# Turned columns of the node stages laid out tile by tile

### What does this kernel compute?

```python
edge_index = jnp.stack([src, dst])
h = jnp.maximum(_layernorm(x, axis=-1), 0.0)
x = x + _L0_gnn_ref(h, edge_index, ...)   # two GAT convolutions, 128 -> 64 -> 128
h = jnp.maximum(_layernorm(x, axis=-1), 0.0)
x = x + _L1_gnn_ref(h, edge_index, ...)   # 8-head attention over edges, Wo, layer norm, 512-wide feed-forward, layer norm
h = jnp.maximum(_layernorm(x, axis=-1), 0.0)
x = x + _L2_gnn_ref(h, edge_weight, src, dst, ...)   # per-node maximum of edge messages, then
#   hidden = relu(z @ W1a + agg @ W1b + b1);  return hidden @ W2 + b2
h = jnp.maximum(_layernorm(x, axis=-1), 0.0)
x = x + _L3_gnn_ref(h, src, dst)          # per-node mean of the gathered rows
```

### What was edited?

Turned columns are now laid out tile by tile: tile s takes the 125 columns from 125 s on, in PSUM, in SBUF and in the arrays of columns in DRAM (`h1_T`, `h2_T`). The accumulator keeps the order of the nodes. Where VectorE combines it with turned columns (`normalise` in the fourth stage, `aggregate` in the fifth), it reads the accumulator with stride four and writes tile by tile. Where TensorE loads accumulator columns as weights (second, third and last stage), `of_tile` stays.

```diff
+    def tile(columns, s):
+        return columns[:, s * NT:(s + 1) * NT]
+    def by_tiles(columns):
+        return columns.rearrange("c (p s) -> c s p", s=WIDE)
+    def tiles(columns):
+        return columns.rearrange("c (s p) -> c s p", s=WIDE)
...
 # first stage
-last = nc.tensor.transpose(of_tile(turned[i % 2], s), y[i % 2][:, s, :], ident[0:NT, 0:NT])
+last = nc.tensor.transpose(tile(turned[i % 2], s), y[i % 2][:, s, :], ident[0:NT, 0:NT])
-last = nc.tensor.matmul(products_of(i % 2)[:, s, :], of_tile(h_T[i % 2], s), W["to_rows"][:], start=True, stop=True)
+last = nc.tensor.matmul(products_of(i % 2)[:, s, :], tile(h_T[i % 2], s), W["to_rows"][:], start=True, stop=True)
 # third stage
-last = nc.tensor.matmul(kv_ps[m][0:NT, s, :], of_tile(h_T[n % 2], 2 * m + s), w_qkv[:, C_IN:QKV], start=True, stop=True)
+last = nc.tensor.matmul(kv_ps[m][0:NT, s, :], tile(h_T[n % 2], 2 * m + s), w_qkv[:, C_IN:QKV], start=True, stop=True)
-last = nc.tensor.matmul(q_ps[0:NT, s, :], of_tile(h_T[n % 2], s), w_qkv[:, 0:C_IN], start=True, stop=True)
+last = nc.tensor.matmul(q_ps[0:NT, s, :], tile(h_T[n % 2], s), w_qkv[:, 0:C_IN], start=True, stop=True)
-last = nc.tensor.transpose(of_tile(h_T_ps, s), y[n % 2][:, s, :], ident[0:NT, 0:NT])
+last = nc.tensor.transpose(tile(h_T_ps, s), y[n % 2][:, s, :], ident[0:NT, 0:NT])
 # fourth stage
-nc.vector.tensor_tensor(conv[n % 2][:], acc[:, 0, cols(n)], acc[:, 1, cols(n)], ALU.mult)
+nc.vector.tensor_tensor(tiles(conv[n % 2][:]), by_tiles(acc[:, 0, cols(n)]), by_tiles(acc[:, 1, cols(n)]), ALU.mult)
-last = nc.tensor.transpose(to[:, s, :], of_tile(columns, s), ident)
+last = nc.tensor.transpose(to[:, s, :], tile(columns, s), ident)
-last = nc.tensor.transpose(of_tile(to, s), rows[:, s, :], ident[0:NT, 0:NT])
+last = nc.tensor.transpose(tile(to, s), rows[:, s, :], ident[0:NT, 0:NT])
-last = nc.tensor.matmul(zs_ps[:, s, :], of_tile(hn_T[n % 2], s), w_src[:], start=True, stop=True)
+last = nc.tensor.matmul(zs_ps[:, s, :], tile(hn_T[n % 2], s), w_src[:], start=True, stop=True)
 # fifth stage
-nc.vector.scalar_tensor_tensor(agg[n % 2][:], dst_ps[n % 2][:, 0:TURN], b_m[:], acc[:, 0, cols(n)], ALU.add, ALU.add
+nc.vector.scalar_tensor_tensor(tiles(agg[n % 2][:]), tiles(dst_ps[n % 2][:, 0:TURN]), b_m[:], by_tiles(acc[:, 0, cols(n)]), ALU.add, ALU.add
-nc.vector.scalar_tensor_tensor(agg[n % 2][:], acc[:, 1, cols(n)], 0.0, agg[n % 2][:], ALU.is_gt, ALU.mult
+nc.vector.scalar_tensor_tensor(tiles(agg[n % 2][:]), by_tiles(acc[:, 1, cols(n)]), 0.0, tiles(agg[n % 2][:]), ALU.is_gt, ALU.mult
-last = nc.tensor.matmul(rows_of(n)[:, s, :], of_tile(hidden[n % 2], s), w_2[:], start=True, stop=True)
+last = nc.tensor.matmul(rows_of(n)[:, s, :], tile(hidden[n % 2], s), w_2[:], start=True, stop=True)
```

More of the change, by code:

```diff
@@ L1881, in normalise @@
                         wait(dve, projected, n - 1)
-                        nc.vector.tensor_tensor(conv[n % 2][:], acc[:, 0, cols(n)], acc[:, 1, cols(n)], ALU.mult).then_inc(conv_ready, 1)
+                        nc.vector.tensor_tensor(tiles(conv[n % 2][:]), by_tiles(acc[:, 0, cols(n)]), by_tiles(acc[:, 1, cols(n)]), ALU.mult).then_inc(conv_ready, 1)
                     nc.vector.memset(eps[:], EPS_LN).then_inc(eps_set, 1)
```

### Where does the old version spend its time?

The page is one execution under the profiler, slowest core; times in us unless marked ns, Lnnn a source line. Parts: engine busy times, 40 slices in busy tenths (PEclk is TensorE's granted clock), DMA queues, the critical chain, the costliest instruction groups (busy, mean ns, idle before and its releaser), DMA issues. The chain is left out here.

```text
span 13290.4 us, 156644 instructions
## 1 busy us (share of the span) xinstructions
PE 7621.4 (57%) x35154; PEld 5591.9 (42%) x35154; DVE 6577.7 (49%) x24798; ACT 5905.2 (44%) x15606; POOL 8115.9 (61%) x8534
## 2 busy tenths in 40 slices
PE   3343343434334336666666679688887775555555
PEld 3333333323333336566666665455555542222223
DVE  4555555545555555666666667333343353323333
ACT  3555555445555554444444446344444443333333
POOL 5666666566666664566666643666666646666665
PEclk8555555555555557899999989666667676666666
DMA  4111111111111114444444433222322231111112
GB/s 86 27 27 28 28 28 27 38 44 28 27 28 28 28 27 128 128 135 134 135 136 134 136 108 102 85 91 91 94 91 91 94 92 47 47 47 47 46 47 58
DMA packets 760297, 944.32 MB, mean 71 GB/s; under 512 B 265793, under 2 KB 549265, under 8 KB 744636
## 3 DMA queue, kind: packets, MB, share of 16 engines
q0 software_dynamic: 292336, 548.21, 17.0%
q1 hardware_dynamic: 467036, 386.09, 9.8%
HBM read 860.14 MB, written 88.72 MB: 71 GB/s over the span
## 5 line engine op out<-in xcount | busy, mean ns | idle before, releaser
L1247 POOL DMA_INDIRECT rows<-table,src_idx x3322 | 3136.2, 944 | 1736.3 <-issue 939.1
L1443 PE MATMUL window<-hot,rows 128*66 128x128 f32 x6656 | 1676.2, 425 | 1439.8 <-issue 725.3
L1247 POOL DMA_INDIRECT rows<-kv_rows,src_idx x1661 | 1570.4, 945 | 1002.1 <-issue 394.3
L1247 POOL DMA_INDIRECT rows<-zs_rows,src_idx x1661 | 1567.0, 943 | 840.9 <-issue 476.1
L1247 POOL DMA_INDIRECT rows<-h_rows,src_idx x1661 | 1566.9, 943 | 814.7 <-issue 488.8
L1443 PEld LDWEIGHTS window<-hot,rows 128*66 128x66 f32 x6656 | 1287.1, 225 | 1590.1 <-issue 799.0
L1418 ACT ACTIVATE hot<-hot,weight,minus 128x128 f32<-128x128 f32 x3328 | 1369.8, 482 | 824.7 <-DVE rescale L1385 384.6
L1348 DVE SCALAR_TENSOR_TENSOR acc<-acc,rescale,window 66x128 f32 x3328 | 1130.7, 340 | 1152.2 <-remote 892.1
L1326 DVE SCALAR_TENSOR_TENSOR picked<-iota_ps,local,acc 128x128 f32<-128x128 f32 x3328 | 1138.8, 342 | 492.1 <-issue 414.8
L2480 PE MATMUL window<-hot,rows 128*128 128x128 f32 x3328 | 725.3, 347 | 1014.2 <-issue 889.4
L2450 DVE TENSOR_TENSOR acc<-acc,window 128x128 f32 x1664 | 480.3, 289 | 1615.6 <-remote 1273.0
(11 more groups left out here) (229 smaller groups left out, 14630.3 us busy)
## 6 DMA issues: line engine op xcount, KB each, us to landing
q_win<-q_rows SPq DMA_DIRECT2D x1664, 64.0 KB
start<-start_row SPq DMA_DIRECT2D x104, 1024.0 KB
rows<-table,src_idx POOLq DMA_INDIRECT x3322
rows<-kv_rows,src_idx POOLq DMA_INDIRECT x1661
rows<-zs_rows,src_idx POOLq DMA_INDIRECT x1661
rows<-h_rows,src_idx POOLq DMA_INDIRECT x1661
seg_start<-start_row SPq DMA_DIRECT2D x208, 64.0 KB
acc<-dst_row SPq DMA_DIRECT2D x10, 1250.0 KB, 6.0
```

Of the source, the lines that this page charges most:

```text
L1247: pool.indirect_dma_start(out=self.rows[slot][:, k, :], out_offset=None, in_=table[:, :], in_offset=bass.IndirectOffsetOnAxis(ap=src_idx[: ...
L1443: last = nc.tensor.matmul(window[0:ROW1, j, k % QUAD, :], gathers.of(g - 1)[:, k, :], hot[j][:, k % QUAD, :], start=True, stop=True)
```

### What were the times without the change?

| | |
|---|---|
| median of 3 runs | 13290.21 us (13272.66 to 13291.45) |
| profiled execution: time / span | 13292.34 us / 13290.4 us |
| busy: PE, PEld, DVE, ACT, POOL | 57%, 42%, 49%, 44%, 61% |

### What did the forecast say?

The prediction took TensorE to be bound by weight loads of turned columns where the change acts. Stage savings of 14 + 20 + 10 + 1 = 45 us gave 13245 us, range 13220 to 13272.

### Did it help?

Change in run time: +0.18%.

The change made the kernel slower: 13301.66 us (median of 39 runs, 13282.13 to 13323.39) against 13278.99 us (39 runs of the kernel before, 13259.65 to 13292.88), a ratio of 1.0018 with a 95% interval of 1.0013 to 1.0023.

The account below looks back on a forecast made before the run.

Parts of the forecast that it names:

- The price of the reads: Fourth and fifth stage: VectorE's stride-four accumulator reads stay near their old price; a strided 128-element copy took 261 ns.
- The way to the other side: Fourth and fifth stage: strided reads slow VectorE by near 1.65, 35 to 45 us, ending near 13300; chance 0.06.
- The fifth stage: Fifth stage: VectorE waits only 9.9 us for the rows, then bounds the turn itself; saving 10 us.
- The fourth stage: Fourth stage: TensorE saves about 1.6 us a turn, but the loop closes through VectorE and ScalarE; saving 1 us.
- The third stage: Third stage: projections shorten by about 1.1 us a turn, 28 us at most, some meeting VectorE's work; saving 20 us.
- The first stage: First stage: the loop contains all eight loads; 25 x 0.75 = 19 us, 14 counted because the transfers are busy.

### Why was the prediction wrong?

The prediction was 13245 us, faster, on the ground that TensorE's weight loads of turned columns get cheaper and VectorE's strided reads of the accumulator stay near their old price. The main cause of the outcome is that second half: the strided reads of 500 columns, one instruction a turn in the fourth node stage and two in the fifth, cost 0.36 to 0.41 us more each, on the engine that bounds these stages. With the new layout but the accumulator read in its own order (which gives the columns to other nodes), the kernel ran 24 us under the kernel before (ratio 0.9984); with the old layout and only the strided reads, 25 us above it (1.0018). The whole change measured 1.0018.

- **The price of the reads: the step that failed.** The prediction put it at nothing, from one copy of 128 elements with a strided source, 261 ns. It had no unstrided copy from SBUF of that size beside it. (The nearest row in order, a product with a scalar of the same size, took 219 ns.) The reads of 500 elements grew by 0.37 us, 0.74 ns an element, which is some 95 ns on 128 elements, so the 261 ns could hold the whole penalty unseen. Measured in the whole change: 0.706 to 1.075 and 0.680 to 1.039 us in the fifth stage, 1.369 to 1.777 in the fourth.
- **The way to the other side was named, and was the true one.** The prediction held that reads slowed like the weight loads, by a factor near 1.65, would end the kernel near 13300 us, and gave slower by over 0.2% a chance of 0.06. The reads' ratio was 1.52 and 1.53 in the fifth stage; in the fourth it is 1.30 with a wait on GpSimd in both times, and 1.57 without it (0.669 to 1.049). That the time came out near 13300 is in part luck: the reads alone cost some 24 us (101.6 - 85.5 in the fifth stage, 316.3 - 308.1 in the fourth), under its 35 to 45, and a collision that it did not name cost another 15. The trace of before had a sign of it: weight loads from SBUF with this stride took 0.24 to 0.26 us against 0.147 from contiguous rows. The Trainium skill, SBUF — State Buffer, Door 1, states 16-byte lines of which each needs at least two hits for full bandwidth, four steps of fp32 being a line. The traces agree: stride two takes 0.707 us, stride four 1.075 in the same instruction, and stride eight 1.053 where stride four took 1.039 in the other; a stride of three was not run.
- **The fifth stage: the loads' gain was there and was more than paid back.** It was put at 10 us. With the accumulator read in its own order 24 turns took 85.5 us against 100.9, a gain of 15.4. The strided reads brought it to 116.8, of which 15.2 us are not the reads themselves: the longer turn put a small factor, both of whose inputs lie in SBUF, under GpSimd's bias sum, 880 ns in the mean, where it took 415 before. Moving that sum behind VectorE's new rows by one wait, with the reads as slow as ever, brought the factor to 163 ns and the 24 turns to 101.6 us. GpSimd's sum starts some 3.1 us after VectorE's sum of the new rows ends, in the changed kernel (10785.56 to 10788.64) as with the accumulator read in its own order (10960.52 to 10963.58), for it waits for a transfer that starts there; so a longer turn shifts what it meets.
- **The fourth stage was read rightly.** The prediction gave it 1 us, because TensorE was off its path: with the accumulator read in its own order it took 308.1 us against 308.9, although eight loads fell from 1.98 to 0.95 us. VectorE's own work was on the path, so the longer read was too: 316.3 us.
- **The third stage gave 1.4 us, not 20.** The prediction counted on projections shortened by about 1.1 us a turn; it saw VectorE wait on TensorE and on GpSimd and held that the second wait began with a projection. Faster loads cut the first wait from 16.0 to 10.5 us and the second grew from 18.7 to 24.8: the turn stayed at 5.93 us. The second wait begins with VectorE's own statistics, as here in the kernel after:

```profile
5211.25 0.87 DVE L842 BATCH_NORM_STATS2 norm_stats<-xn 125x6 f32<-125x128 f32 x4
...
5212.57 0.30 ACT L851 ACTIVATE norm_std<-norm_mean_var,eps 125x4 f32<-125x4 f32 x1 [3.13 <-DVE norm_mean_var L846]
5212.77 0.58 ACT L1017 ACTIVATE q<-q_ps 125x512 f32<-125x512 f32 x1
...
5213.43 1.27 POOL L954 TENSOR_TENSOR q<-q,b_qkv 125x512 f32<-125x512 f32 x1 [3.43 <-ACT q L1017]
...
5214.66 1.26 POOL L950 TENSOR_TENSOR x<-x,bias 125x512 f32<-125x512 f32 x1
...
5216.02 1.13 DVE L982 SCALAR_TENSOR_TENSOR xn<-conv_ps,rden,x 125x128 f32<-125x128 f32 x4 [1.25 <-POOL x L950]
```

  TensorE had the products by 5211.6, but ScalarE copies q only after the root that waits for VectorE; two sums on GpSimd follow, and VectorE needs the second. No weight load lies in this loop of 5.93 us. With the copy put ahead of the root the turn fell to 5.64 us at a granted clock of 1.00, but the new loop led through TensorE's projections: turns with a stretch at 0.50 in them took some 7.33, and the stage 147.1 us against 140.5 from first copy to last.
- **The first stage gave 2.1 us, not 14.** The eight loads were in the loop, as predicted, but fell only from 1.93 to 1.80 us; the saving of 0.75 us a turn that the prediction counted on was read in the third and fifth stage, whose stretches have a granted clock of 0.91 and 0.95. The 1.00 printed for the first stage is no measurement, for the trace has no clock record before 246 us (before) and 291 us (after). Its loads take what loads take elsewhere at 0.50, which is 1.2 GHz. At the end of the fourth stage, after first (a stretch with its clock, 0.50, third from the end, and the loads in it), then before, where 8275 to 8285 us has 0.50 too:

```profile
8268.50:8276.00 7.50, 3.17 (x12) 2.48 (x12) 2.65 (x16) 2.72 (x7) 2.53 (x2) 0.50 0.22 73
8273.45 1.77 PEld L2084 LDWEIGHTS bank<-w_src,hn_T 128*125 128x125 f32 x8 [3.33 <-ACT hn_T L1974]
...
8277.61 1.90 PEld L2072 LDWEIGHTS bank<-w_src,hn_T 128*125 128x125 f32 x8 [3.61 <-ACT hn_T L1962]
```

  There, too, order saves 0.13 us on eight loads, and four loads of transposes take 0.71 us as in the first stage. So the stage ran, by these durations, at the lower clock, where the stride costs almost nothing.

### What carries over to other kernels?

A stride does not vanish when it is moved from one engine to another: price it on the engine that receives it, by a row of the same operation and length with and without it, and ask first which engine bounds the stage. Here the engine that was relieved had slack in one stage and little more than half a microsecond a turn to give in the other, and the engine that was loaded had next to none. A saving read in one stage holds in another only at the same granted clock. An instruction that gets longer also moves what comes after it, and a 0.16 us operation can land under another engine's 1.3 us one.

### What was not expected of the hardware?

- VectorE reads fp32 from SBUF with a stride of two elements at full pace (0.707 us for 500) and with strides of four and eight at about 1.5 times the time in order (1.075 against 0.707, 1.053 against 0.680); a second strided input adds almost nothing (1.049 against 1.040 us alone, 1.78 against 1.70 with a wait on GpSimd in both).
- A VectorE operation as small as 125 x 4 can wait out a whole GpSimd operation: the factor took 0.16 us alone and 0.98 when GpSimd's sum had begun. The Trainium skill, SBUF — State Buffer, Who interferes with whom, states that a VectorE operation with two SBUF inputs and a GpSimd operation that reads SBUF exclude each other. The traces agree: with GpSimd's sum moved away, the factor took 163 ns in the mean, and with the accumulator read in its own order the sum of the new rows, with one input in PSUM, ran beside GpSimd's sum in 0.69 us.
- What a stride costs a weight load depends on the granted clock: eight fp32 loads of 128 x 125 took 1.90 to 2.10 us with stride four and 0.95 to 1.26 in order at 1.00, but 1.90 and 1.77 at 0.50.
